# A graph network's edge layers: gathers of bodies that hold no edges are left out

## What was changed

GpSimd and SyncE no longer walk over the bodies in pairs but over the blocks and the bodies of each block. GpSimd gathers a body's second half only where the block's node of highest degree reaches it, and it doesn't gather the body beyond the last block. The semaphores of the second halves alternate by a running count of second halves; SyncE waits for a second half only where one was gathered, and signals VectorE in either case. What VectorE, TensorE and ScalarE do is the same as before. The second halves of both landing buffers are set to zero once in each edge layer.

```diff
--- before.py
+++ after.py
@@ -841,6 +841,8 @@
 
     def open(self, v):
 
+        self.nc.vector.memset(self.land[:, :, H:S, :], 0.0)
+        v.drain()
         for h in range(HALVES):
             v.sem_inc(self.rows_used[h], 2)
 
@@ -848,12 +850,19 @@
 
         return (bodies + (1 - p)) >> 1
 
-    def in_pairs(self, eng, bodies, visit):
-
-        with eng.Fori(0, self.of_parity(bodies, 0)) as j:
-            visit(j * 2, j, 0)
-            with eng.If(j * 2 + 1 < bodies):
-                visit(j * 2 + 1, j, 1)
+    def each_body(self, eng, visit):
+
+        with eng.Fori(0, self.z.blocks) as b:
+            many, whole, first = self.block(eng, b)
+            seconds = self.second(eng, b)
+            with eng.Fori(0, many) as i:
+                visit(eng.snap((first + i).with_bounds(min_val=0, max_val=self.z.bodies - 1)), i < whole, seconds + i)
+
+    def by_parity(self, eng, n, visit):
+        with eng.If((n & 1) < 1):
+            visit(0)
+        with eng.If((n & 1) > 0):
+            visit(1)
 
     def load_words(self, sp, body, p):
         sp.dma_start(self.words[:, p, :, :], self.rows(body)).then_inc(self.words_in, 16)
@@ -866,37 +875,64 @@
     def feed(self, sp, hop, bodies, kinds_done=None):
 
         base = hop * (bodies + 2)
+        all_seconds = self.all_second(sp)
         self.load_words(sp, 0, 0)
         self.pass_words(sp, base)
         self.load_words(sp, 1, 1)
 
-        def step(n, j, p):
-            for h in range(HALVES):
-                stand(sp, self.sp_turns, self.rows_in[p][h],
-                      (hop * self.of_parity(bodies, p) + j) * (16 * H) + 16 * H)
-                sp.sem_inc(self.rows_ready[h], 1)
-                if not h:
-                    self.pass_words(sp, base + n + 1)
+        def go_on(n, p):
             if kinds_done:
                 stand(sp, self.sp_turns, kinds_done, hop * (bodies + 1) + n + 1)
             self.load_words(sp, n + 2, p)
 
-        self.in_pairs(sp, bodies, step)
+        def step(n, has_second, seconds):
+            def first_half(p):
+                stand(sp, self.sp_turns, self.rows_in[p][0],
+                      (hop * self.of_parity(bodies + (-1), p) + (n >> 1)) * (16 * H) + 16 * H)
+                sp.sem_inc(self.rows_ready[0], 1)
+
+            self.by_parity(sp, n, first_half)
+            self.pass_words(sp, base + n + 1)
+            s = hop * all_seconds + seconds
+            with sp.If(has_second):
+                self.by_parity(sp, sp.snap(s), lambda q: stand(sp, self.sp_turns, self.rows_in[q][1],
+                                                               (s >> 1) * (16 * H) + 16 * H))
+            sp.sem_inc(self.rows_ready[1], 1)
+            self.by_parity(sp, n, lambda p: go_on(n, p))
+
+        self.each_body(sp, step)
+        for h in range(HALVES):
+            sp.sem_inc(self.rows_ready[h], 1)
+        self.pass_words(sp, base + bodies)
+        last = sp.snap(bodies + (-1))
+        self.by_parity(sp, last, lambda p: go_on(last, p))
         self.pass_words(sp, base + bodies + 1)
 
     def gather_all(self, pool, hop, bodies, table):
 
-        def step(n, j, p):
-            stand(pool, self.turns, self.words_ready, hop * (bodies + 2) + n + 1)
-            for h in range(HALVES):
-
-                stand(pool, self.turns, self.rows_used[h], hop * bodies + n + 1)
-                for s in range(h * H, (h + 1) * H):
-                    pool.indirect_dma_start(
-                        self.land[:, p, s, :], None, table[:, :],
-                        bass.IndirectOffsetOnAxis(ap=self.words[:, p, s, 0:1], axis=0)).then_inc(self.rows_in[p][h], 16)
-
-        self.in_pairs(pool, bodies, step)
+        all_seconds = self.all_second(pool)
+
+        def half(p, h, landed):
+            for s in range(h * H, (h + 1) * H):
+                pool.indirect_dma_start(
+                    self.land[:, p, s, :], None, table[:, :],
+                    bass.IndirectOffsetOnAxis(ap=self.words[:, p, s, 0:1], axis=0)).then_inc(landed, 16)
+
+        def step(n, has_second, seconds):
+            s = hop * all_seconds + seconds
+
+            def both(p):
+                stand(pool, self.turns, self.words_ready, hop * (bodies + 2) + n + 1)
+
+                stand(pool, self.turns, self.rows_used[0], hop * bodies + n + 1)
+                half(p, 0, self.rows_in[p][0])
+                with pool.If(has_second):
+                    stand(pool, self.turns, self.rows_used[1], hop * bodies + n + 1)
+                    self.by_parity(pool, pool.snap(s), lambda q: half(p, 1, self.rows_in[q][1]))
+
+            self.by_parity(pool, n, both)
+
+        self.each_body(pool, step)
 
     def landed(self, n, k):
         half = slice(k * H, (k + 1) * H)
```

## What the kernel has to compute

```python
edge_index = jnp.stack([src, dst])
h = jnp.maximum(_layernorm(x, axis=-1), 0.0)
x = x + _L0_gnn_ref(h, L0_gnn_edge_emb, L0_gnn_q_w, L0_gnn_k_w, edge_index, edge_type_64, 0)
h = jnp.maximum(_layernorm(x, axis=-1), 0.0)
x = x + _L1_gnn_ref(h, edge_index, L1_gnn_Ws, L1_gnn_Wd, L1_gnn_att_s, L1_gnn_att_d, L1_gnn_b)
...
x = x + _L3_gnn_ref(h, L3_gnn_rel_emb, L3_gnn_neigh_w, src, dst, edge_type_474)

# layer 0, three times ("hops"): head = src, tail = dst
t = agg[tail]
left = agg[head] @ q_w
right = jnp.tanh(rel * t @ k_w)
att = jnp.sum(left * right, axis=1)          # then a softmax over the edges of each head
msg = w[:, None] * rel * t                    # summed by head

# layer 3, once
comp = ent_emb[src] + rel_emb[rel_id]
score = jnp.sum(comp * ent_emb[dst], axis=-1) # then a softmax over the edges of each dst
neigh = jax.ops.segment_sum(comp * norm[:, None], dst, num_segments=n_nodes)
return jnp.tanh(neigh @ neigh_w)
```

## The kernel as it stood

| what | before |
|---|---|
| median of three runs | 10,835.07 us |
| the profiled execution's own time | 10,830.81 us |
| its span in the trace | 10,829.0 us |
| TensorE busy | 6,746.9 us (62%) |
| VectorE busy | 7,986.2 us (74%) |
| ScalarE busy | 5,754.5 us (53%) |
| GpSimd busy | 6,921.5 us (64%) |
| the gathers of the two edge layers (3744) | 3,596.3 us, 961 ns each |
| mean granted TensorE clock | 0.77 of full speed |

### Profiler output for the unedited kernel

One profiled execution on the slowest core, in us unless ns is written; L12 is line 12 of the kernel. 1 busy time (PEld: TensorE's weight loads), 2 busy tenths in 40 slices (PEclk: granted clock), 3 DMA queues, 4 the chain that ended last, 5 costly groups with the idle time before them and its releaser, 6 DMA issues. The chain is left out here.

```text
span 10829.0 us, 223526 instructions
## 1 busy us (share of the span) xinstructions
PE 6746.9 (62%) x64938; PEld 5475.7 (51%) x64939; DVE 7986.2 (74%) x22059; ACT 5754.5 (53%) x12392; POOL 6921.5 (64%) x5770
## 2 busy tenths in 40 slices
PE   3984952236666566656666467676676668466665
PEld 2973952235554454545555355455554544366665
DVE  9779778847777677767777678778787870477776
ACT  4224222236666566646666477767777760155554
POOL 0777731057776777767777488868868710466665
PEclk8555555568887788778888798889898889777777
DMA  0111114322223223223222211111111126322222
GB/s 22 57 37 28 60 36 144 124 62 53 52 53 48 49 53 53 52 45 52 53 53 53 39 49 43 49 43 45 49 37 49 49 86 249 73 48 46 46 45 44
DMA packets 420007, 630.47 MB, mean 58 GB/s; under 512 B 273511, under 2 KB 330305, under 8 KB 396201
## 3 DMA queue, kind: packets, MB, share of 16 engines
q0 software_dynamic: 192432, 385.10, 17.0%
q1 hardware_dynamic: 160080, 158.87, 4.7%
q10 hardware_dynamic: 67401, 85.32, 2.2%
HBM read 527.43 MB, written 103.02 MB: 58 GB/s over the span
## 5 line engine op out<-in xcount | busy, mean ns | idle before, releaser
L895 POOL DMA_INDIRECT l_land<-table,l_words x3744 | 3596.3, 961 | 1342.5 <-issue 1158.6
L1682 POOL DMA_INDIRECT ell<-gat_stage_pay,gat_stage_at x816 | 1929.5, 2365 | 248.6 <-issue 248.6
L1365 PE MATMUL left_product_ps<-k_w,messageT 128*128 128x128 f32 x5616 | 1045.5, 343 | 530.2 <-ACT messageT L1400 530.2
L1365 PEld LDWEIGHTS left_product_ps<-k_w,messageT 128*128 128x128 f32 x5616 | 881.4, 239 | 736.6 <-ACT messageT L1400 736.6
L2231 PE MATMUL rel_ps<-relation_parts,hot 128*128 128x128 bf16 x11328 | 831.1, 248 | 414.8 <-DVE hot L2330 414.8
L1779 ACT COPY gat_probT<-gat_ps 128x512 f32<-128x512 f32 (+1 forms) x2100 | 1026.5, 550 | 112.8 <-PE gat_ps L1722 100.1
L2231 PEld LDWEIGHTS rel_ps<-relation_parts,hot 128*128 128x128 bf16 x11328 | 810.7, 114 | 436.2 <-DVE hot L2330 436.2
L244 POOL DMA_INDIRECT ell<-pay,position x816 | 842.4, 1032 | 289.3 <-issue 280.0
L1359 PE MATMUL left_turned_ps<-ident,message 128*128 128x128 f32 x2808 | 560.2, 334 | 725.4 <-DVE message L1491 725.4
L1722 PE MATMUL gat_ps<-ident,gat_logit 128*128 128x128 f32 x3750 | 629.7, 307 | 605.1 <-ACT gat_logit L1771 589.7
L1416 ACT ACTIVATE weighed<-kept,l_prob 128x128 f32 x2784 | 888.9, 391 | 59.1 <-ACT l_prob L961 59.0
(11 more groups left out here) (332 smaller groups left out, 15741.2 us busy)
## 6 DMA issues: line engine op xcount, KB each, us to landing
gcn_edges<-counts SPq DMA_DIRECT2D x50, 1600.0 KB, 8.1
l_land<-table,l_words POOLq DMA_INDIRECT x3744
rows<-low_dram SPq DMA_DIRECT2D x34, 1536.0 KB
counts<-pair_turned_sb ACTq DMA_DIRECT2D x12, 3200.0 KB, 9.4
logs<-pair_logs ACTq DMA_DIRECT2D x12, 3200.0 KB, 18.2
ell<-pay,position POOLq DMA_INDIRECT x816
ell<-gat_stage_pay,gat_stage_at POOLq DMA_INDIRECT x816
l_words<-ell SPq DMA_DIRECT2D x476, 8.0 KB
```

The source lines that it names most:

```text
L895: pool.indirect_dma_start(self.land[:, p, s, :], None, table[:, :], bass.IndirectOffsetOnAxis(ap=self.words[:, p, s, 0:1], axis=0)).then_i ...
L1365: mm = pe.matmul(right_ps[:, k * H + j, :], messageT[:, k, j, :], k_w[:, :], start=True, stop=True)
L1682: pool.indirect_dma_start(c.ells[1][:, :], bass.IndirectOffsetOnAxis(ap=stage_at[n % 2][:, t:t + 1], axis=0), stage_pay[n % 2][:, t, :], N ...
```

## Timing with the edit

Run time stayed within half a per cent, down by 0.24%.

The changed kernel takes 10,809.38 us (median of 17 runs, 10,790.26 to 10,824.88), the kernel before 10,835.22 us beside it (17 runs). The ratio is 0.9976, 95% interval 0.9969 to 0.9984: faster by 26 us, a quarter of one per cent. The profiled execution took 10,806.32 us, its span is 10,804.6 us.

A forecast was written before the change was run, and what follows sets the result against it. GpSimd's gathers were taken to set layer 0's pace. Half bodies 86 us and the extra body 9 us, less 30 us for branches, gave 65 us off: 10,775 us, 8 times in 10 between 10,690 and 10,860.

The forecast's parts named there:

- The gain of each half body: Layer 0: four gathers dropped save 5.0 us of GpSimd time, about 2.4 us kept, 36 times: 86 us.
- The standstill behind a half body: Layer 0: GpSimd stands still some 2.6 us for landing and signalling before the next body's words are passed on.
- VectorE's waits of 1.7 us: Layer 0: GpSimd's gathers set the pace while VectorE waits 1.7 us at a time for words SyncE passes on.
- The extra body beyond the last block: End of each layer 0 pass: dropping its eight gathers frees about 3 us each time, 9 us.
- The new branches: GpSimd and SyncE: branches and plan words read for every block, allowed 10 us a pass, 30 us.
- The strongest way to the slower side: Branches cost GpSimd 0.5 us in each of 348 bodies, 174 us; kernel near 10,915 us; slower by over 0.2%: 0.20.
- Layer 3: Second edge layer, one pass: GpSimd waits for VectorE 173 us in all, so fewer gathers are worth nothing.

## Looking back

### Why the prediction's direction was right and its size was not

The prediction was 10,775 us. Its sum took 65 us off, which gives 10,770. The kernel moved by 26 us, from 10,835 to 10,809: inside the range and the right way, but 0.4 of the forecast.

**The main cause.** GpSimd does 240 gathers less, 1.25 us each, but after each half body (a body of which only the first half is gathered) it now stands still until it gets the next body's words, which name the rows to gather and are passed on only once the half has landed. That takes 4.4 us in the mean in layer 0's first pass; over the ordinary gap of 0.3 us that is 4.1, so that of 5.0 us saved 0.9 are left. Over this pass 65 us of gathers were saved and 51 us more stood still, and GpSimd's way from the first gather to the end of the last body's became 14 us shorter. Two runs show that the standstill held the kernel: with the words passed on before the landing, GpSimd's waits at these places fell from 57.6 to 21.1 us a pass and the kernel by some 28 us; with the empty slots spread over 128 rows of zeros they fell to 38.1 us and the kernel by some 40.

A second bound stands behind it: VectorE's chain with ScalarE needs 1,138.5 us for a pass when only half of the gathers are left, where the pass had taken 1,174.8. With the words passed on early, 24 us of new waits for VectorE came up between the halves of bodies; with VectorE's sum over the slots cut away as well, the kernel fell by another 118 us. This bound of 36 us a pass lies above the 29 us that were forecast for a pass's half bodies, so it is not what the forecast missed by.

**The gain of each half body, forecast at 2.4 us, 36 times.** This is the step that failed. There were 39, and layer 0 gained 32.1 us, 0.8 us each. The standstill behind a half body was priced at 2.6 us, from the time between the first gather of layer 0 and its first product. In the first pass it measured 2.9 to 7.8 us: 1.6 to 6.5 us until the half has landed, 0.2 to 0.4 us for SyncE, and 1.0 us from the words' being passed to GpSimd's next gather, a part that the forecast left out. The landing was mis-sized because the gathers at the start of a layer have an edge in every slot, while in most half bodies many slots are empty, and these all read one row of zeros. With the empty slots spread over 128 rows the landing was 1.6 us and the standstill 2.9 us everywhere, 2.6 over the ordinary gap; layer 0 then took 78 us less than before the change, near the 86 forecast for it, and the kernel 0.9938 of the time before (the kernel before did not run with the rows spread). A sign of the long landing stood in the waits of the kernel before: a longest gap of 5.5 us between gathers, which lay behind the last body of block 0, where nearly all slots are empty.

**VectorE's waits of 1.7 us, read as room.** The forecast took from VectorE's waiting for words, 1.7 us at a time, that what GpSimd saves shortens the pass in full. The waits showed that GpSimd set the pace, and it did, but not by how much. When words came early, VectorE's waits for SyncE fell from 106.7 to 20.3 us in the first pass, and its waits for ScalarE's weighted rows rose from 59.1 to 92.8. With half of the gathers left out, VectorE and ScalarE took 9.9 us a body (1,138.5 us over 115 steps) against 10.2 before: the room was 36 us a pass, not the 144 us that VectorE had waited for SyncE in it.

**The extra body beyond the last block, forecast at 3 us a pass.** No gain shows: with it gathered again, the first two passes followed each other at 1,247.5 us in place of 1,250.3.

**The new branches, allowed at 30 us.** Too much. Gaps between gathers stayed at 0.30 us, at the ends of blocks with a full last body too; layer 0's first gather started 2.1 us later. The strongest way to the slower side, 0.5 us a body on GpSimd, did not come. It was luck that this allowance hid part of the miss: without it the sum would have been 95 us.

**Layer 3, forecast at nothing.** Right: 1,367.7 us before and 1,365.8 after; GpSimd waits for VectorE there for 227.8 us in place of 173.0.

### What to carry to other kernels

An engine that waits a little at every step is not shown to have that much room: when its input comes early the wait can move to the next engine of its loop. Before pricing fewer gathers, ask what the loop behind them takes when nothing is late; a run that leaves half of the gathers out tells it. And where a shorter step is followed by a handoff that waits for that step's landing, the landing time comes onto the path: pass on early what doesn't depend on it. Padding that points to one and the same row can cost more than the handoff: spreading it over 128 rows gave some 40 us here, the early words some 28.

### What the runs showed of the hardware

Gathers in which many partitions read the same row of device memory landed late here. In the first pass of the changed kernel, the half that is gathered of a half body landed 1.6 us after its last gather in block 7, whose highest degree of 36 reaches all four slots, 3.8 us in block 12, whose highest degree of 33 reaches one of them, and 6.5 us in block 0, where only the node of highest degree, 58, fills any. With the empty slots spread over 128 rows of zeros it was 1.5 to 1.7 us in all 13. With the same 184,752 packets and 369.35 MB, the share of the DMA engines' time that GpSimd's queue took went from 14.6% to 13.0%, as these two lines of the pages show (changed kernel, then the spread rows):

```profile
q0 software_dynamic: 184752, 369.35, 14.6%
```
```profile
q0 software_dynamic: 184752, 369.35, 13.0%
```

In the kernel before it was 17.0% at 385.10 MB: the change took away 4% of the bytes and 14% of the packets' time. The Trainium skill's page "DMA: Bandwidth & Descriptors", section "Anatomy of one DMA — SWDGE (gpsimd) path", puts some 2.0 us on a DMA's setup and completion, most of it completion. The 1.6 us of the halves with an edge in every slot are near that, the 3.8 and 6.5 us of those that read mostly one row are not.
